# Softmax weights of a cross-attention in pieces of two pairs over half the tokens

**Profiler page.** The page is one execution under the profiler, slowest core; times in us unless marked ns, Lnnn a source line. Parts: engine busy times, 40 slices in busy tenths (PEclk is TensorE's granted clock), DMA queues, the critical chain, the costliest instruction groups (busy, mean ns, idle before and its releaser), DMA issues. The chain is left out here.

```text
span 1699.9 us, 31154 instructions
## 1 busy us (share of the span) xinstructions
PE 1663.9 (98%) x11035; PEld 850.0 (50%) x11036; DVE 1146.6 (67%) x2247; ACT 942.6 (55%) x1418; POOL 443.8 (26%) x768
## 2 busy tenths in 40 slices
PE   4999999999999999999999999999999999999998
PEld 4545555455564655645544444444444444444443
DVE  7766555665556654666456878777877777777776
ACT  6865555555555555555546655555655565555542
POOL 0000000000000000000000555556555655565555
PEclk7999999999999999999999999999999999999999
DMA  6473444543544526355237755566556545655421
GB/s 236 149 274 108 173 169 160 206 146 136 197 165 162 191 83 250 126 176 191 94 149 289 275 195 191 216 240 235 191 216 239 184 193 222 247 216 203 173 75 75
DMA packets 81621, 315.18 MB, mean 185 GB/s; under 512 B 5408, under 2 KB 9760, under 8 KB 71840
## 3 DMA queue, kind: packets, MB, share of 16 engines
q1 hardware_dynamic: 81568, 314.47, 50.2%
HBM read 184.43 MB, written 130.02 MB: 185 GB/s over the span
## 5 line engine op out<-in xcount | busy, mean ns | idle before, releaser
L91 PE MATMUL ps_s<-x_hi,g_hi 128*128 128x512 f16 x1024 | 388.6, 380 | 0.0
L100 PE MATMUL ps_o<-u,p_hi 128*128 128x512 f16 x1024 | 388.4, 379 | 0.0
L92 PE MATMUL ps_s<-x_lo,g_hi 128*128 128x512 f16 x1024 | 388.2, 379 | 0.0
L93 PE MATMUL ps_s<-x_hi,g_lo 128*128 128x512 f16 x1024 | 388.1, 379 | 0.0
L101 PE MATMUL ps_o<-u,p_hi 128*128 128x512 f16 x1024 | 388.1, 379 | 0.0
L102 PE MATMUL ps_o<-u,p_lo 128*128 128x512 f16 x1024 | 388.1, 379 | 0.0
L554 ACT ACTIVATE s<-ps_s,c_bias 128x512 f32<-128x512 f32 x256 | 176.1, 688 | 305.7 <-PE ps_s L93 302.5
L1018 ACT ACTIVATE p_hi<-ps_bc 128x512 f16<-128x512 f32 x256 | 151.4, 592 | 248.1 <-DVE ps_bc L1136 247.9
L690 DVE TENSOR_TENSOR score_max<-score_max,tile_max 128x1 f32<-128x1 f32 x257 | 40.6, 158 | 307.2 <-ACT s L554 305.5
L1266 POOL TENSOR_TENSOR y<-y,gamma_b 128x512 f32<-128x512 f32 x124 | 157.7, 1271 | 295.1 <-ACT y L1030 295.1
L761 POOL PARTITION_ALL_REDUCE key_max<-early_max x1 | 0.7, 711 | 882.2 <-DVE early_max L699 882.2
(11 more groups left out here) (123 smaller groups left out, 2496.8 us busy)
## 6 DMA issues: line engine op xcount, KB each, us to landing
scores<-s SPq DMA_DIRECT2D x30, 2048.0 KB, 7.6
x<-xT_in SPq DMA_DIRECT2D x32, 1024.0 KB, 9.4
u_halves<-u_out SPq DMA_DIRECT2D x64, 512.0 KB, 3.4
u<-u_halves SPq DMA_DIRECT2D x16, 2048.0 KB, 11.1
s_more<-scores SPq DMA_DIRECT2D x16, 2048.0 KB, 8.1
y<-x_in SPq DMA_DIRECT2D x32, 1024.0 KB, 10.0
out<-y SPq DMA_DIRECT2D x31, 1024.0 KB, 4.3
s<-scores SPq DMA_DIRECT2D x14, 2048.0 KB, 7.9
```

What stands on the lines that cost most here:

```text
L91: pe.matmul(out, lhs_hi, rhs_hi, start=first, stop=False)
L92: pe.matmul(out, lhs_hi, rhs_lo, start=False, stop=False)
L93: return pe.matmul(out, lhs_lo, rhs_hi, start=False, stop=last)
L100: pe.matmul(out, lhs_hi, rhs_hi, start=False, stop=False, skip_group_check=True)
```

**Timings so far.**

| what | value |
|---|---|
| median of three runs | 1700.93 us (1700.65 to 1701.12) |
| the profiled execution: its time, its span | 1701.66 us, 1699.9 us |
| PE, PEld busy over the span | 1663.9 us (98%), 850.0 us (50%) |
| DVE, ACT, POOL busy over the span | 1146.6 us (67%), 942.6 us (55%), 443.8 us (26%) |
| mean granted TensorE clock | 0.994 |
| sums of two units that follow each other, chain of waits | at 1612.20 and 1636.64 us |
| PE matmul `spread` (L938), 920 to 1690 us | x496, 2.9 us of idle time before it |
| DVE scaling of a weight bank (L1136) waiting for `spread`, from 920 us | 67.9 us, 86 times |

**Task.**

```python
qh = (q @ Wq + bq).reshape(Bn, Tq, H, DK)
kh = (k @ Wk + bk).reshape(Bn, Tk, H, DK)
vh = (v @ Wv + bv).reshape(Bn, Tk, H, DK)
attn = jnp.einsum('bqhd,bkhd->hbqk', qh, kh)
attn = attn * mask[None]
attn = attn - jnp.max(attn)
attn = jnp.exp(attn) * mask[None]
attn = attn / (jnp.sum(attn, axis=-1, keepdims=True) + 1e-15)
out = jnp.einsum('hbqk,bkhd->bqhd', attn, vh).reshape(Bn, Tq, H * DK)
out = out @ Wo + bo
x = out + residual
mu = jnp.mean(x, axis=-1, keepdims=True)
var = jnp.mean((x - mu) ** 2, axis=-1, keepdims=True)
return (x - mu) / jnp.sqrt(var + 1e-05) * gamma + beta
```

**Change tried.** A weight bank now holds two pairs for 256 tokens where it held one pair for 512, and there are four such banks and three product banks. Eight `spread` calls of two matmuls, at eight places of a unit, become two calls of eight matmuls: behind product 2 and behind product 15. Each matmul reads only the 32 rows of `r_all` and `sel_bc` that are not zero for its pairs and tokens, and the four banks of a call lie in four different row groups, issued in turn. DVE and ACT handle the same number of elements per instruction; their order within a unit is new, and a unit's products go over the pairs as 0, 1, 4, 5, 2, 3, 6, 7.

```diff
-SBANKS, GBANKS, OBANKS, RBANKS = 2, 4, 4, 3
+SBANKS, GBANKS, OBANKS, RBANKS = 2, 4, 3, 4
...
+        order = (0, 1, 4, 5, 2, 3, 6, 7)
+        def by_tokens(n):
+            return isinstance(n, int) and n < 2
+        def pieces(n, half):
+            if by_tokens(n):
+                return [(j, 2 * j, half) for j in (0, 2, 1, 3)]
+            return [(j, 4 * (j % 2) + 2 * half, j // 2) for j in range(RBANKS)]
+        def o_bank(first, u, t):
+            k = u * TB + t
+            return ps_o[1 if k == 0 and not first else (k - 1) % OBANKS]
+        def o_since(first, u, t):
+            return OBANKS if first else {0: 2, 1: 4, 2: 2, 3: 4}.get(u * TB + t, OBANKS)
...
         def spread_at(first, u):
-            places = (2, 5, 8, 11, 14, 17, 20, 23)
...
+            return ((18, 28), (10, 20), (5, 17))[u] if first and u < 3 else (2, 15)
...
-            def spread(n, s, p):
-                if p == 0:
+            def spread(n, s, half):
+                if half == 0:
                     pe.wait_ge(r_all_done, n + 1)
-                pe.wait_ge(p_lo_done, n * NP + (p + 1 if p >= RBANKS else (2, 3, 1)[p]))
-                for th in range(2):
-                    mm = pe.matmul(ps_bc[p % RBANKS][:, th * HT:(th + 1) * HT], sel_bc[:, p, th, :], r_all[:, s, :],
-                                   start=True, stop=True)
-                mm.then_inc(r_spread, 1)
+                pe.wait_ge(p_lo_done, n * NP + half * RBANKS + RBANKS)
+                of = pieces(n, half)
+                for side_by_side in ((of[0:2], of[2:4]) if by_tokens(n) else (of,)):
+                    for k in range(2):
+                        for j, pair, th in side_by_side:
+                            rows = slice(32 * (2 * th + pair // 4), 32 * (2 * th + pair // 4) + 32)
+                            mm = pe.matmul(ps_bc[j][:, k * HT:(k + 1) * HT], sel_bc[rows, pair + k, th, :], r_all[rows, s, :],
+                                           start=True, stop=True, skip_group_check=True)
+                    mm.then_inc(r_spread, len(side_by_side))
...
-                    if t == 0:
-                        pe.wait_ge(p_lo_done, n * NP + p + 1 + RBANKS)
-                        if first and u == 0 and p + RBANKS < NP:
-                            spread(0, 0, p + RBANKS)
+                    if by_tokens(n):
+                        if t % 2 == 0 and p % 2 == 0:
+                            pe.wait_ge(p_lo_done, n * NP + RBANKS + 2 * t + order.index(p) // 2 + 1)
+                    elif t == 0 and p == 0:
+                        pe.wait_ge(p_lo_done, n * NP + RBANKS + NP)
...
# ACT, a unit (groups after the first; turns = first unit of a group)
+                    if not turns:
+                        fill(n, first, u, 2)
+                    if more:
+                        round_p(n + 1, s, 0, 1, 2, 3)
+                    norm(g if u else g - 1, (u - 1) % UNITS, 3)
                     if more3:
                         exps(n + 3, u + 3, 0)
                         exps(n + 3, u + 3, 1)
+                    if turns:
+                        fill(n, first, u, 2)
+                    if more:
+                        round_p(n + 1, s, 4)
+                    fill(n, first, u, 3)
...
# DVE, a unit
+            def half(n, u, h, behind_first=None, behind_third=None):
+                s, i = u % 2, RBANKS * h
+                scale_p(n, u, i)
+                scale_p(n, u, i + 1)
+                split_p(n, s, i)
+                if behind_first is not None:
+                    behind_first(n + 1)
+                scale_p(n, u, i + 2)
+                split_p(n, s, i + 1)
+                scale_p(n, u, i + 3)
+                split_p(n, s, i + 2)
+                if behind_third is not None:
+                    behind_third(n + 1)
+                split_p(n, s, i + 3)
...
+                    if more:
+                        half(n, u + 1, 0)
+                    residual(g, u, 0, first)
+                    if more:
+                        half(n, u + 1, 1)
+                    residual(g, u, 1, first)
+                    if more2:
+                        invert(n + 1)
+                    residual(g, u, 2, first)
+                    if more2:
+                        second_part(n + 1)
+                        third_part(n + 1, u % 2)
+                    residual(g, u, 3, first)
```

More of the change, by code:

```diff
@@ L818, in output_phase, with piece, of_pairs, of_bank @@
         y_stored = [sem(f"y_stored{i}") for i in range(UNITS)]
+        order = (0, 1, 4, 5, 2, 3, 6, 7)
[5 more added lines that the diff above has]
+            return [(j, 4 * (j % 2) + 2 * half, j // 2) for j in range(RBANKS)]
+        def piece(n, i):
+            return pieces(n, i // RBANKS)[i % RBANKS]
+        def of_pairs(a, first, th):
+            return a[:, first:first + 2, th * HT:(th + 1) * HT]
+        def of_bank(j):
+            return ps_bc[j][:, :].rearrange("r (a t) -> r a t", a=2)
+        def o_bank(first, u, t):
[3 more added lines that the diff above has]
+            return OBANKS if first else {0: 2, 1: 4, 2: 2, 3: 4}.get(u * TB + t, OBANKS)
         def products(first, u):
             if first and u == 0:
-                return [(t, p) for p in range(NP) for t in range(2)] + [(t, p) for t in range(2, TB) for p in range(NP)]
-            return [(t, p) for t in range(TB) for p in range(NP)]
+                return [(t, p) for p in order for t in range(2)] + [(t, p) for t in range(2, TB) for p in order]
+            return [(t, p) for t in range(TB) for p in order]
+        OWN_AT = 8
         def spread_at(first, u):
-            places = (2, 5, 8, 11, 14, 17, 20, 23)
-            if first and u < 3:
-                places = ((17, 17, 18, 22, 24, 26, 28, 30), (8, 8, 9, 12, 14, 17, 20, 23), (3, 3, 4, 7, 10, 13, 17, 20))[u]
-            return {k: [p for p in range(NP) if places[p] == k] for k in places}
+            return ((18, 28), (10, 20), (5, 17))[u] if first and u < 3 else (2, 15)
         def sums_at(first, u):
-            return (20, 13, 11)[u] if first and u < 3 else 15
+            return (18, 20, 17)[u] if first and u < 3 else 15
         def scores_of(u):
@@ L951, in unit @@
                         pe.wait_ge(bo_filled, n * TB + t + 1)
+                    if first and u == 0 and k == OWN_AT:
+                        spread(0, 0, 1)
                     if more and k in spread_at(first, u):
-                        for pair in spread_at(first, u)[k]:
-                            spread(n + 1, 1 - s, pair)
+                        spread(n + 1, 1 - s, spread_at(first, u).index(k))
                     if more2 and k == sums_at(first, u):
                         sums(n + 2, u + 2)
-                    if t == 0:
-                        pe.wait_ge(p_lo_done, n * NP + p + 1 + RBANKS)
-                        if first and u == 0 and p + RBANKS < NP:
-                            spread(0, 0, p + RBANKS)
+                    if by_tokens(n):
[3 more added lines that the diff above has]
+                        pe.wait_ge(p_lo_done, n * NP + RBANKS + NP)
                     cols = slice(t * P, (t + 1) * P)
-                    mm = add_product(pe, ps_o[t % OBANKS][:, :], (p_hi[:, s, p, cols], p_lo[:, s, p, cols]),
+                    mm = add_product(pe, o_bank(first, u, t)[:, :], (p_hi[:, s, p, cols], p_lo[:, s, p, cols]),
                                      (u2[:, b, place(p), 0, :], u2[:, b, place(p), 1, :]))
@@ L978, in _ @@
             pe.matmul(ps_bc[0][0:1, 0:P], score_max[:, 0:1], eye[:, :], start=True, stop=True).then_inc(max_turned, 1)
-            for o in ps_o[0:2]:
-                write_once(o)
+            for t in range(2):
+                write_once(o_bank(True, 0, t))
             pe.wait_ge(max_found, 1)
@@ L983, in _ @@
               .then_inc(max_spread, 1)
[L985 to L988, removed]
+            for _ in range(2 * WARM + 2):
+                write_once(o_bank(True, 0, 2))
+            spread(0, 0, 0)
             sums(1, 1)
@@ L1012, in r_second, with round_p, fill @@
                 act.activation(r_mid[:, :], rest, ACT.Copy).then_inc(r_mid_done, 1)
[L1014 to L1023, removed]
+            def round_p(n, s, *which):
+                for i in which:
+                    j, first_pair, th = piece(n, i)
+                    if i == 0:
+                        act.wait_ge(o_summed, TB * n + TB)
+                    act.wait_ge(p_scaled, n * NP + i + 1)
+                    act.activation(of_pairs(p_hi[:, s, :, :], first_pair, th), of_bank(j), ACT.Copy).then_inc(p_hi_done, 1)
+            def fill(n, first, u, t):
+                u = u % UNITS
+                act.wait_ge(y_added, n * TB + t + 1 + TB - o_since(first, u, t))
+                act.activation(o_bank(first, u, t)[:, :], bo_b[:, :], ACT.Copy, scale=P_SCALE * U_SCALE).then_inc(bo_filled, 1)
             def norm(g, u, t):
@@ L1030, in norm, with fill_next @@
```

(113 more changed lines are left out.)

**After the run.** Faster: a run takes 1.6% less time than it did.

The changed kernel takes 1673.38 us (median of four runs, 1672.67 to 1673.68) against 1700.79 us for the kernel before in the same session: 27.4 us less, a ratio of 0.9838 with a 95% interval of 0.9821 to 0.9855. One execution of one of the experiments' kernels (1906.62 us, at a mean granted clock of 0.85) fell in a slower state of the chip and is left out of its median.

A forecast was written before the change was run, and what follows sets the result against it. PE, busy 50.00 of 50 us in the second phase, was taken as the bound. Some 0.85 us saved a unit over 31 units is 26 us; less 2 us of waits, the forecast was 1677 us, range 1664 to 1700.

The forecast's parts named there:

- PE bounds the second phase: Second phase: PE is busy 50.00 of 50 us, so its savings shorten the end until another engine's order becomes the limit.
- Row groups side by side: Spread bursts: matmuls on different row groups run four at a time, so eight of 256 columns take two steps, 0.22 us.
- What a burst costs: Behind products 2 and 15: 0.4 to 0.6 us a burst, about 0.9 us for the two in a unit.
- The saving: Per unit of the second phase: eight spreads' 1.76 us go, two bursts' 0.9 come, saving some 0.85 us.
- The change of the array's form: Around a burst on PE: 0.09 us going in and an estimated about as much coming out.
- Waits, 2 us for the first units and group changes: First units and group changes: PE waits for DVE and ACT work the bursts need; 2 us taken off the gain.
- The other side, 1715 us: Per unit: DVE, ACT and product-bank chain 1.3 us late, uses up 0.85, adds 0.45; 1715 us; chance of slower 0.16.
- the one microsecond counted: Behind the second burst: DVE's parts of the next inverse ready about a microsecond before product 2 of the next unit.
- The ring of three product banks: Second phase: the shorter ring of product banks, named as part of the late chain, 1.3 us late per unit.

**Why the prediction was right, and where its sizes were off.**

The main cause of the 27.4 us is that the spreads' matmuls, each on 32 rows of a row group of its own, run four at a time, so that eight hold PE for two steps of 0.108 us instead of eight; with 0.2 us for the change of the array's form in and out, the spreads of a unit cost 0.75 us instead of 1.73. With all 128 rows put back in these matmuls alone, and all else as changed, the kernel took 1700.99 us, 0.9999 of the kernel before (0.9989 to 1.0008): the whole gain hangs on the row groups, and neither the two bursts in place of eight spreads nor the new banks and orders give any of it on balance. With all of them on 32 rows of one group it took 1710.22 us, so narrow matmuls by themselves gain nothing.

Point by point:

- **PE bounds the second phase, so what it saves there shortens the end: right.** PE was busy 50.00 of 50 us before and after, and the unit fell by 0.98 us, just what its spreads cost less (1.73 to 0.75 us).
- **Row groups side by side: right, on evidence that showed less.** The evidence was eight matmuls in the first phase that held PE for 0.56 us, where one after the other at 0.22 they would take 1.76. They use 64 rows but also only 64 columns of the array (`64*64`), so the comparison holds two effects. The eight matmuls just ahead of them in the kernel before have the same columns and all 128 rows:

```profile
432.26 1.05 PE L147 MATMUL ps_f<-wo,kv_hi 128*64 128x512 f16 x8
```

They hold PE for 0.98 us (432.26 to 433.24), so the row groups' own part was 0.98 to 0.56 us, with two groups; that four would work side by side was carried over from two. It came true. The Trainium skill, TensorEngine Tiling (Array Packing), under Key Properties, states that different tiles can load weights and multiply in parallel; the trace agrees, with 0.33 us from a burst's start to the next product where the same eight on 128 rows take 0.87.
- **What a burst costs: the mis-sized term.** The prediction allowed 0.4 to 0.6 us a burst and 0.9 for two, since eight weight loads might need the 0.56 us of the first phase. Measured were 0.42 and 0.33 us, 0.75 together. The loads don't count: the trace has the eight of a burst within 0.12 us. The eight of the first phase didn't need 0.56 us either, as the kernel before shows in its timeline of weight loads; the 0.56 us are two steps of 512 columns, 0.43 us, and the change of form:

```profile
433.24 0.14 PEld L152 LDWEIGHTS ps_f<-wo,v_lo 64*64 64x64 f16 x8 [0.41 <-issue]
```

The saving was 0.98 us a unit instead of 0.85. Over 31 units this one term makes the 4 us between the forecast 1677 and 1673.4 us; what the waits cost more (0.7 us) and the 0.5 us that were there before the first spread nearly cancel.
- **The change of the array's form, 0.09 us in and about as much out: right.** It was 0.09 in and 0.11 out. With all eight on one row group a burst cost 1.07 us, 0.20 more than the 0.87 of the same eight on 128 rows. Bursts cut into halves, one product apart, made a unit 0.43 us longer with the same matmuls, 0.21 us for each extra pair of changes. The Trainium skill, on the same page and under the same heading, says that changing the tiling mode drains TensorE; the trace agrees that a change is not free, with these 0.21 us for going in and out, and doesn't show what they are spent on.
- **Waits, 2 us for the first units and group changes: nearly right.** The first units gave back 2.7 us (5.5 us of PE's waits instead of 2.8). Of the 5.5 us, 3.0 were spent on weight banks that DVE has to free before a burst, four at once where a spread needed one, 2.1 on the inverse sums, which DVE had late, and 0.4 on a product bank. At the group changes there was no wait at all.
- **The other side, 1715 us by a chain over DVE and ACT that comes late: it did not come.** The chain had more room than the one microsecond counted. DVE's last step before the burst at 1319.08 us, in the timeline of DVE in the changed kernel:

```profile
1316.50 0.48 DVE L1201 SCALAR_TENSOR_TENSOR r_all<-r_mid,part,ps_both 128x256 bf16<-128x256 bf16 x1 [0.45 <-ACT r_mid L1050]
```

It ends at 1316.98 us, 2.1 us ahead of the burst. The ring of three product banks, which this rival named too, has less room than that: at a group change ACT has the bank filled 1.34 us before PE wants it (1305.99 and 1307.33 us), and only because the sums, 1.87 us of PE's work, stand ahead of that product. When the bursts were halved and the sums moved one product back, PE waited 0.71 to 0.77 us there, once in each of seven units.

**What to carry to other kernels.**

Where small matmuls with few useful rows stand between large ones on a full PE, lay their rows in different groups of 32 and their outputs in different banks, and issue them as one burst. For the 256-column matmuls here the time was that of the fullest group plus about 0.2 us for going in and out (0.42 us for eight on four groups, against 0.63 us as two bursts of four), and next to another matmul of a tiled form part of the change was already paid (0.33 us ahead of the sums). Fewer rows in one group gained nothing (1.07 us). Before moving such a burst, look at which waits the work beside it hides.

**What the hardware showed that was not expected.**

- The order of issue inside a burst hardly counts, and matmuls on different row groups don't start in it. With both matmuls of a row group one behind the other the burst took 0.43 us instead of 0.42, and the kernel 1673.60 us. In that order only the first, third, fifth and seventh are on four different groups; yet four start within 0.03 us and the other four more than 0.1 us behind the first, while on a single group the second starts more than 0.11 us behind the first. The Trainium skill, TensorE: Matmul & The Clock Gate, The mechanism, says that matmuls start and end in program order. Here the starts differ from that, and the measurement decides: a matmul on a busy group that held back those behind it would have made the burst 0.32 us longer.
- Weight loads on different row groups overlap as well: the eight of a burst take 0.09 us each and lie within 0.12 us. With all 128 rows they come one by one, each with a matmul, over 0.97 us. The timeline of weight loads, first of the changed kernel at the burst behind product 2, then of the kernel with all 128 rows at its own:

```profile
1319.07 0.12 PEld L975 LDWEIGHTS ps_bc<-r_all,sel_bc 32*128 32x128 bf16 x8 [0.42 <-issue]
```

```profile
1309.05 0.97 PEld L975 LDWEIGHTS ps_bc<-r_all,sel_bc 128*128 128x128 bf16 x8
```
